# A four-layer graph network on Trainium2: layer 0's zero-fill of its weight table, tile by tile

## The edit

The fill becomes 32 DMAs, one for each tile, in the order FILL: the first two piece tiles, the 25 destination tiles, the other pieces. At most four are under way, each on one of four semaphores; SyncE waits for each in turn and counts it on `zero0_out`. A new small DMA brings the last destination of each of the first four windows, and VectorE computes from it the number of tiles of FILL that must be clear. GpSimd reads this number ahead of windows 0 to 3 and waits for it; ahead of window 4 it waits for all 32.

```diff
+FILL = [NT, NT + 1] + list(range(NT)) + list(range(NT + 2, NT + T // PB))
+EARLY = 4
...
+            with nc.allow_non_contiguous_dma(reason="the last edge of each early window"):
+                sp.dma_start(ends_w[0:1, :], dst[W * P - 1:EARLY * W * P:W * P].unsqueeze(0)).then_inc(ends_in, 16)
...
             sp.wait_ge(zeroed, 1)
-            table = weights0.rearrange("e c -> (e c)")
-            clear(sp, table[0:CELLS].rearrange("(p t) -> p t", p=P), CELLS // P // 1024, 1024, zero0_out)
+            tiles0 = weights0[0:CELLS, :].rearrange("(t p n) c -> t p (n c)", p=P, n=NP)
+
+            def cleared_tile(k):
+                sp.wait_ge(cleared[k % 4], 16 * (k // 4) + 16)
+                sp.sem_inc(zero0_out, 1)
+            for k, tile in enumerate(FILL):
+                if k >= 4:
+                    cleared_tile(k - 4)
+                clear(sp, tiles0[tile], 4, NP // 4, cleared[k % 4])
+            for k in range(TILES - 4, TILES):
+                cleared_tile(k)
...
-            pool.wait_ge(zero0_out, 16)
+            pool.wait_ge(fill_due_set, 1)
             for w in range(NW):
+                if w < EARLY:
+                    last = pool.value_load(fill_due[0:1, w:w + 1], min_val=3, max_val=NT + 2)
+                    pool.wait_ge(zero0_out, last)
+                if w == EARLY:
+                    pool.wait_ge(zero0_out, TILES)
                 add0(w)
...
             tally.done(dve.tensor_tensor(trash, key, trash, ALU.subtract), apart)
+            dve.wait_ge(ends_in, 16)
+            step(dve.tensor_copy(reach[:, :], ends_w[:, :]))
+            step(dve.tensor_scalar(reach[:, :], reach[:, :], 1.0 / NV, -(NV - 1) / 2 / NV, ALU.mult, ALU.add))
+            step(dve.tensor_scalar(reach[:, :], reach[:, :], ROUND, -ROUND, ALU.add, ALU.add))
+            tally.done(dve.tensor_scalar(fill_due[:, :], reach[:, :], 1.0, 3.0, ALU.mult, ALU.add), fill_due_set)
```

More of the change, by code:

```diff
@@ L190, in gnn_program @@
         dst0, piece_dst, due = sb("dst0", [P, 1], I32), sb("piece_dst", [P, PIECES], I32), sb("due", [1, P], I32)
+        ends_w, reach = sb("ends_w", [1, EARLY], I32), sb("reach", [1, EARLY])
+        fill_due = sb("fill_due", [1, EARLY], I32)
         zidx, eidx = sb("zidx", [P, NT], I32), sb("eidx", [P, NT], I32)
@@ L340, in gnn_program @@
         zero0_out, zero_out, zero3_out = sem("zero0_out"), sem("zero_out"), sem("zero3_out")
+        cleared = [sem(f"cleared{s}") for s in range(4)]
+        ends_in, fill_due_set = sem("ends_in"), sem("fill_due_set")
         tab_out = sem("tab_out")
```

## The computation

```python
h = relu(layernorm(x))
Wh = h @ W + b                                   # [3125, 64]
base = adj_v * softplus(c0 * deg_v + c1) * (src != dst)
sim = dot(Wh[src], Wh[dst]) / max(|Wh[src]| * |Wh[dst]|, 1e-8)
prop_pos = segment_sum((base * relu(sim))[:, None] * Wh[dst], src)
prop_neg = segment_sum((base * -relu(-sim))[:, None] * Wh[dst], src)
x = x + scale * (a0 * prop_pos + a1 * prop_neg + a2 * Wh)
# layer 1: relational attention; layer 2: gated edge network; layer 3: GATv2 and a feed-forward part
```

## Where the time went without the edit

| what | number |
|---|---|
| time, median of 3 runs | 5458.55 us (5458.1 to 5464.73) |
| profiled execution: time, span | 5454.14 us, 5452.2 us |
| the fill `weights<-zero`: issue, landing after issue | at 16.98 us, 130.9 us |
| first scatter of GpSimd (L679) | at 148.8 us |
| L679 on GpSimd | x784, 829.5 us busy, mean 1058 ns |
| store of the node table `tab0` (L816), which GpSimd needs after window 5 | issued at 432.09 us |
| GpSimd's gather of it (L640) | from 603.30 us |
| tiles of the table taken in by VectorE (L1563, four to a tile) | from 642.5 to 1268.1 us, 235.5 us idle before it for the loads |

### Its profile

One profiled execution on the slowest core, in us unless ns is written; L12 is line 12 of the kernel. 1 busy time (PEld: TensorE's weight loads), 2 busy tenths in 40 slices (PEclk: granted clock), 3 DMA queues, 4 the chain that ended last, 5 costly groups with the idle time before them and its releaser, 6 DMA issues.

```text
span 5452.2 us, 62157 instructions
## 1 busy us (share of the span) xinstructions
PE 2898.0 (53%) x10645; PEld 1413.7 (26%) x10645; DVE 4041.3 (74%) x10615; ACT 778.0 (14%) x1976; POOL 3590.8 (66%) x3635
## 2 busy tenths in 40 slices
PE   5743374136677000006455555554787777828983
PEld 4522121013566000003122222221333323303332
DVE  8857995245999997655677777745788888888982
ACT  0000021010000014540122222220000000003330
POOL 0677777771777887765777777743777777715651
PEclk9999976565999555555787767765889999869995
DMA  9121364211544338871565555524999999918980
GB/s 382 55 85 37 114 244 153 79 67 66 191 161 163 118 122 316 300 271 49 177 179 181 181 179 181 180 83 150 307 308 310 312 310 306 313 49 313 334 296 13
DMA packets 454207, 1040.84 MB, mean 191 GB/s; under 512 B 129077, under 2 KB 247325, under 8 KB 423796
## 3 DMA queue, kind: packets, MB, share of 16 engines
q1 hardware_dynamic: 162930, 580.42, 29.2%
q0 software_dynamic: 131968, 217.09, 14.5%
q10 hardware_dynamic: 159234, 242.47, 12.7%
HBM read 560.07 MB, written 477.20 MB: 190 GB/s over the span
## 4 chain that ended last, share of the span: by engine, by line
POOL 49%; issue 20%; PE 13%; DVE 10%; DMA 5%; another core or an unknown queue 2%; DVEq 1%; POOLq 0%; ACT 0%; ACTq 0%; SPq 0%
POOL arena L646 32%; POOL weights L679 15%; PE psum L1248 3%; PE psum L1197 3%; PE psum L1198 3%; DMA arena<-tab,ring 3%; PE psum L1032 2%; DVE arena L2029 1%; DVE arena L1770 1%; DVE arena L1534 1%; POOL agg L666 1%; POOL arena L666 1%; DVE arena L1957 1%; DVE arena L1672 0%
## 5 line engine op out<-in xcount | busy, mean ns | idle before, releaser
L646 POOL DMA_INDIRECT arena<-tab,ring x2352 | 2338.1, 994 | 717.5 <-issue 702.8
L1197 PE MATMUL psum<-arena,ident 128*128 128x512 f32 x1176 | 779.5, 751 | 732.4 <-DMA arena<-tab,ring 569.3
L679 POOL DMA_INDIRECT weights<-arena x784 | 829.5, 1058 | 382.9 <-issue 238.7
L1534 DVE SCALAR_TENSOR_TENSOR arena<-arena,ns 128x64 f32<-128x64 f32 (+2 forms) x2351 | 868.6, 369 | 186.6 <-ACT arena L864 49.1
L1198 PE MATMUL psum<-arena,ident 128*128 128x512 f32 x1176 | 724.2, 702 | 0.0
L1197 PEld LDWEIGHTS psum<-arena,ident 128*128 128x128 f32 x1176 | 260.7, 237 | 1155.6 <-issue 627.9
L744 POOL TENSOR_TENSOR arena<-arena,score 128x256 f32<-128x256 f32 x294 | 232.5, 816 | 281.0 <-DMA arena<-spill 126.8
L1248 PE MATMUL psum<-arena,ident 128*128 128x512 f32 x784 | 362.5, 608 | 68.9 <-DVE arena L2029 68.6
L1957 DVE SCALAR_TENSOR_TENSOR arena<-psum,rowb 128x1024 f32<-128x1024 f32 x196 | 239.0, 1219 | 194.8 <-PE psum L1198 194.6
L1198 PEld LDWEIGHTS psum<-arena,ident 128*128 128x128 f32 x1176 | 270.2, 230 | 377.0 <-issue 377.0
L1120 PE MATMUL psum<-arena 64*128 64x400 f32 x512 | 158.6, 705 | 359.9 <-DVE arena L1581 352.2
(11 more groups left out here) (366 smaller groups left out, 4490.0 us busy)
## 6 DMA issues: line engine op xcount, KB each, us to landing
put<-zero SPq DMA_DIRECT2D x98, 1040.0 KB
arena<-put SPq DMA_DIRECT2D x98, 1040.0 KB, 7.7
spill<-arena ACTq DMA_DIRECT2D x98, 1024.0 KB, 5.4
arena<-spill SPq DMA_DIRECT2D x98, 1024.0 KB
state<-arena ACTq DMA_DIRECT2D x147, 512.0 KB, 3.4
weights<-zero SPq DMA_DIRECT2D x1, 51200.0 KB, 130.9
arena<-weights SPq DMA_DIRECT2D x32, 1600.0 KB, 7.8
put<-zero SPq DMA_DIRECT2D x14, 3584.0 KB
```

The lines of the kernel that those rows point to most:

```text
L646: pool.indirect_dma_start(out=rows[:, h, k, :], out_offset=None, in_=table[:, :], in_offset=bass.IndirectOffsetOnAxis(ap=ring[:, h, word + ...
L679: pool.indirect_dma_start(out=weights0[:, :], out_offset=bass.IndirectOffsetOnAxis(ap=words0[:, g, k:k + 1], axis=0), in_=words0f[:, g, K ...
L1197: pe.matmul(place, lhsT=ident[:, :], rhs=rows_of[0][:, s, columns, 0:width], start=True, stop=False)
L1534: beats.add(dve.scalar_tensor_tensor(out=rows[:, s, k, :], in0=before, scalar=mark(ns, g, k), in1=rows[:, s, k, :], op0=ALU.mult, op1=ALU. ...
```

## Measured

Faster: a run takes 1.5% less time than it did.

| | before | after |
|---|---|---|
| time, median (us) | 5460.51 (5458.1 to 5464.73, 4 runs) | 5378.26 (5375.4 to 5383.42, 4 runs) |
| profiled execution: time, span | 5454.14, 5452.2 | 5383.42, 5381.5 |
| first scatter of layer 0 starts | 148.8 | 61.7 |
| last of the 784 scatters starts | 1226.6 | 1140.7 |
| first put of layer 1 starts | 1325.3 | 1239.6 |

The ratio is 0.985, with a 95% interval of 0.9835 to 0.9865: 82.3 us faster.

What follows compares the result with a forecast made beforehand. The prediction took GpSimd's 784 scatters to bound layer 0, idle at first only for the fill. 148.8 - 62 = 87 us earlier, less 5 us for slowed scatters and collisions: 5458.6 - 82 = 5376 us, 8 in 10 between 5364 and 5412 us.

Steps and rivals of the forecast that it cites:

- GpSimd starts at about 62 us, when VectorE has the words of window 0: Start of layer 0's scatter: VectorE has window 0's words at about 60.5 us; start moves from 148.8, 87 us earlier.
- Some 11 tiles are clear by then, and window 0 needs four: Fill begun at 17 us, 3.9 us a tile: some 11 clear at 61 us; windows 0 to 3 need four to about 10.
- VectorE's steps and the read of the count cost 1 us of it: Ahead of the first scatter: VectorE's four small steps and the read of the count take 1 us of the 62 us start.
- The fill is ahead of the windows: done by 160 or 200 us at the latest, window 4 at about 345 us: Layer 0, windows 0 to 4: window 4 comes at about 345 us, long after the fill's end, even at 160 or 200 us.
- GpSimd asks for the node table at about 517 us: Within layer 0: the later node table is stored well before GpSimd asks for it at about 517 us.
- the 71 us given: Layer 0's scatter: a window takes 71 us, at 52 us for 41 scatters.
- 5 us are lost to scatters slowed by full DMA engines and to changed collisions: Deduction of 5 us for scatters slowed while DMA engines are full (share 1.02) and for changed collisions with the loads.
- the forecast 82 us: Whole kernel: the total gain taken off 5458.6 us, from 87 us at the start less 5 us.
- VectorE follows GpSimd late in the scatter, so the end moves with it: Late in layer 0's scatter: VectorE, busy 34.5 us of 100, follows GpSimd; an earlier scatter ends the layer earlier.
- All that follows layer 0 shifts with it: After layer 0: everything is in order and shifts with it, by the 82 us in the sum.
- The way to no gain: the scatters' packets crawl behind the fill's and GpSimd stands still: During the fill: no column gained by 148 us, fill until about 210 us, 5519 us; slower by over 0.2%: 0.02.

Runs made afterwards that it cites:

- second comparison: The changed kernel once more, unaltered, run beside the other experiments against the kernel before at 5453.81 us: 5367.32 us, ratio 0.9837.

## Looking back

### Why the prediction was right

Main cause: GpSimd's 784 scatters bound layer 0, and they began only when the whole 50 MB of zeros had landed. The change lets them begin at 61.7 instead of 148.8 us, 87.1 us earlier, and the time falls by about as much as the start moves. With the wait for all tiles put back and everything else of the change kept, the first scatter came 9.2 us later than before, the last one 5.9 us later, and the kernel was 9.1 us slower. With 20 tiles waited for, the first scatter came 43.9 us earlier and the kernel was 42.2 us faster. With the change in full it was 82.3 us faster in the first comparison and 86.5 us in a second one, of 87 us at the start. The form of the fill brings nothing by itself.

Point by point:

- *GpSimd starts at about 62 us, when VectorE has the words of window 0.* It started at 61.75 us, and its wait of 57.2 us ended with VectorE. Right.
- *Some 11 tiles are clear by then, and window 0 needs four.* SyncE had issued 13 of the 32 DMAs by 61 us and, with four under way, so counted 9 tiles: the first at 24.8 us, each further one some 4.2 us later and not 3.9 us. Mis-sized, and nothing hung on it.
- *VectorE's steps and the read of the count cost 1 us of it.* They cost nothing that can be seen: with constants in their place the first scatter came at 61.7 us too. VectorE would have waited 1.29 us for TensorE at that place anyway. The estimate for the start met only because window 0's words came at about 60.8 us rather than 60.5 us, and GpSimd's first scatter 0.9 us later.
- *The fill is ahead of the windows: done by 160 or 200 us at the latest, window 4 at about 345 us.* SyncE counted the last tile at 164.6 us, and the first scatter of window 4 started at 347.6 us. Right, with 183 us to spare for the wait for all tiles. The counts ahead of windows 0 to 3 did not hold GpSimd either: up to 400 us its only long wait is the one that ended with VectorE.
- *GpSimd asks for the node table at about 517 us.* It did at 498.9 us. The 517 us are near the 603.3 us of the kernel before less the 87 us of the start; the lead at that place was 104.4 us, because the slow stretch of GpSimd's scatters, 0.24 us more each beside VectorE's work from 472 to 620 us, lay mostly ahead of the mark in the kernel before and mostly behind it in the changed one. Six windows at the 71 us given would have said 488 us. The step was wrong by 18 us, and nothing hung on it, because the store of the table had been issued at 434 us.
- *5 us are lost to scatters slowed by full DMA engines and to changed collisions.* This term was put too high in layer 0. Scatters landed after 6.6 us instead of 2.1 us, but GpSimd issued one each 1.26 us as ever, with up to 56 under way before it waits for one. Layer 0 gave back 1.2 us (87.1 at its first scatter, 85.9 at its last) in the first profile and 0.4 us in a second. That the first comparison's 82.3 us meets the forecast 82 us so closely is luck: its profiled execution lost 15 us in layers 1 to 3, a second one 8 us, and the second comparison's median is 86.5 us faster.
- *VectorE follows GpSimd late in the scatter, so the end moves with it.* Right: after the last scatter the same 7 us load and the same last tile follow, and layer 1's first put came 85.7 us earlier. VectorE was still idle for 44 us of 100 from 1000 us on, and its waits for the tiles of the table fell from 235.5 to 148.6 us, by 86.9 us.
- *All that follows layer 0 shifts with it.* Not wholly, in the profiles: of 85.7 us at layer 1's begin, 70.8 us were left at the last gather, 78.9 us in a second profile, 81.0 us with constants for the counts. With 20 tiles waited for, a lead of 44.3 us did not shrink (46.1 us), so how much of this is due to the change stays open.
- *The way to no gain: the scatters' packets crawl behind the fill's and GpSimd stands still.* The crawl exists, 4.5 us on each landing, but landings are not what GpSimd waits for: it has up to 56 scatters under way. The fill did not drag on to 210 us either; its last tile was counted at 164.6 us, against 157.1 us without scatters beside it.

### What to carry to other kernels

When an engine that bounds a stage waits for one large transfer, ask which part of it the first pieces of work touch, and what would hold the engine next: here the next limit (VectorE's words, at 61 us) alone said how much there was to win. Here a start that moved by 44 and by 87 us on the bounding engine moved the end of the stage by as many, while the follower had idle time up to that end; look for this idle time in the last stretch of the stage. No run here used it up. A transfer cut into pieces may itself be slower (its end came 9 us later here), which costs nothing once nobody waits for its end.

### What the runs showed of the hardware

- Indirect DMAs of GpSimd, 128 values each, went out at 1.26 us apiece beside a fill that kept the DMA engines' share at 1.01 to 1.02; their landing grew from 2.1 to 6.6 us, and the rate of the same fill fell from 409 GB/s (30 to 60 us) to 369 GB/s (100 to 140 us).
- The same scatter took 0.96 us of GpSimd in general and 1.20 us while VectorE ran L1523, an elementwise operation of two SBUF inputs, so that the lead swelled from 87 to 104 us and went back to 86 us without any other change in GpSimd's work. That L1523 is the cause rests on its falling together in time with the slow scatters in both kernels.
- A fill with rows of 3200 bytes and four 1.6 MB DMAs under way moved 407 GB/s, one of rows of 4096 bytes in a single DMA 420 GB/s, and GpSimd was released 9.2 us later by the first, whose last tile SyncE counted at 157.1 us. Of the 9.2 us 2.0 are a later issue.
